# A Flamingo-style gated block: the order of two groups of transposes on TensorE in the batch loop

### What is the reference?

```python
# x (8, 256, 512), ctx (8, 256, 512)
k = layernorm(x)                                   # per token
y = wkv(time_decay, time_first, k, ctx)            # recurrence over 256 tokens; uses exp(k)
x = x + tanh(g_xattn) * y
h = activation_quant(layernorm(x))                 # 127 / max|.| per token, rounded
gate, up = h @ wq_gate.T, h @ wq_up.T              # weights rounded to -1, 0, 1; 512 -> 2048
a = subln(up * relu(gate) ** 2)
x = x + tanh(g_ffn) * (activation_quant(a) @ wq_down.T)   # 2048 -> 512
```

### What does the change do?

In the loop body of TensorE, `turn_xq(nxt, 0)` moves ahead of `turn_exp(third, 1)`. The lists of all other engines stay as they are.

```diff
                 gate_up(b, 1, 2)
                 down(prev, 1)
                 gate_up(b, 1, 3)
+                turn_xq(nxt, 0)
                 turn_exp(third, 1)
-                turn_xq(nxt, 0)
                 turn_q(b, 0, 0)
                 gate_up(nxt, 0, 0)
```

### What did one profiled run look like?

How to read it: one execution, slowest core, us unless ns; L and a number is a source line. 1 busy time by engine, 2 the same in 40 slices (tenths; PEclk the granted TensorE clock), 3 DMA queues, 4 the chain that set the end, 5 groups by cost and what they waited for, 6 DMA issues and landing times.

```text
span 260.4 us, 4104 instructions
## 1 busy us (share of the span) xinstructions
PE 210.1 (81%) x1238; PEld 112.2 (43%) x1238; DVE 226.6 (87%) x376; ACT 234.3 (90%) x378; POOL 209.3 (80%) x281
## 2 busy tenths in 40 slices
PE   0112326596599989998999899989998999999985
PEld 0111212242245544554455445544654445444544
DVE  5888989999999999999999999999988866595681
ACT  5589999999999999999999999999999989798930
POOL 1305999989999988998899889989987899989720
PEclk9999999979999999999999999999999999999999
DMA  6999999240003012301140204010101010100112
GB/s 226 393 387 377 387 387 399 87 165 26 0 0 89 35 44 78 105 20 63 60 122 0 87 37 122 3 40 0 43 0 42 0 44 1 40 3 0 40 43 81
DMA packets 15637, 26.54 MB, mean 102 GB/s; under 512 B 896, under 2 KB 5376, under 8 KB 15488
## 3 DMA queue, kind: packets, MB, share of 16 engines
q1 hardware_dynamic: 15328, 26.22, 28.5%
q10 hardware_dynamic: 288, 0.07, 0.1%
HBM read 22.09 MB, written 4.19 MB: 101 GB/s over the span
## 4 chain that ended last, share of the span: by engine, by line
PE 64%; POOL 17%; DMA 5%; issue 4%; SPq 3%; DVE 3%; ACT 2%; POOLq 0%; DVEq 0%
PE ps_out L445 18%; PE ps_gu L405 18%; PE ps_gu L413 17%; PE ps_turn_q L431 5%; DMA v_in<-ctx_v 5%; POOL stage_b L1312 4%; POOL wu L1362 3%; SPq L288 3%; PE ps_y L375 2%; POOL ratio L1294 2%; PE ps_wkv L366 2%; POOL stage_b L1354 2%; POOL wg L1362 1%; ACT xq_t L610 1%; PE ps_turn_q L392 1%
## 5 line engine op out<-in xcount | busy, mean ns | idle before, releaser
L1312 POOL TENSOR_TENSOR stage_b<-stage_b,subln_b 128x512 f32<-128x512 f32 x63 | 80.1, 1290 | 0.6
L405 PE MATMUL ps_gu<-wg,xq_t 128*128 128x512 bf16 x256 | 67.4, 387 | 5.6 <-DVE stage_b L923 4.2
L413 PE MATMUL ps_gu<-wu,xq_t 128*128 128x512 bf16 x256 | 67.2, 386 | 1.3 <-POOL wu L1362 1.1
L445 PE MATMUL ps_out<-wd,stage_q 128*128 128x512 f16 x240 | 54.3, 379 | 0.4 <-DVE out_sb L1001 0.4
L923 DVE TENSOR_TENSOR stage_b<-ps_gu,relu_sq 128x512 f32<-128x512 f32 x64 | 43.6, 683 | 9.7 <-ACT relu_sq L642 7.5
L638 ACT ACTIVATE relu_sq<-ps_gu 128x512 f32<-128x512 f32 x64 | 37.8, 593 | 3.7 <-PE ps_gu L405 3.6
L642 ACT ACTIVATE relu_sq<-relu_sq 128x512 f32<-128x512 f32 x63 | 39.3, 628 | 0.6
L413 PEld LDWEIGHTS ps_gu<-wu,xq_t 128*128 128x128 bf16 x256 | 25.3, 100 | 33.2 <-issue 2.2
L928 DVE TENSOR_REDUCE am<-stage_b 128x1 f32<-128x2048 f32 x15 | 34.1, 2274 | 3.4 <-POOL stage_b L1312 3.4
L864 DVE TENSOR_TENSOR_SCAN hist<-decay_row,ps_wkv 128x1024 f32<-128x1024 f32 x16 | 36.5, 2279 | 0.2
L620 ACT ACTIVATE stage_q<-ps_turn_q 128x1024 f16<-128x1024 f16 x31 | 31.7, 1021 | 5.4 <-PE ps_turn_q L431 4.5
(11 more groups left out here) (111 smaller groups left out, 345.3 us busy)
## 6 DMA issues: line engine op xcount, KB each, us to landing
x_in<-x SPq DMA_DIRECT2D x8, 512.0 KB, 3.7
v_in<-ctx_v SPq DMA_DIRECT2D x8, 512.0 KB, 4.5
stage_a<-w_gate_t SPq DMA_DIRECT2D x4, 1024.0 KB, 11.9
stage_b<-w_up_t SPq DMA_DIRECT2D x4, 1024.0 KB, 14.1
out<-out_sb SPq DMA_DIRECT2D x15, 256.0 KB, 2.1
stage_q<-w_down_t SPq DMA_DIRECT2D x2, 1024.0 KB, 14.4
stage_a<-w_down_t SPq DMA_DIRECT2D x2, 1024.0 KB, 9.0
subln_b<-subln SPq DMA_DIRECT2D x1, 1024.0 KB, 12.4
```

The source lines that it names most:

```text
L405: last = pe.matmul(gate_bank(g)[:, :], xq_t[:, b.parity, k, s * P:(s + 1) * P], wg[:, k, j * CH:(j + 1) * CH], start=(k == 0), stop=(k == ...
L413: last = pe.matmul(up_bank(g)[:, :], xq_t[:, b.parity, k, s * P:(s + 1) * P], wu[:, k, j * CH:(j + 1) * CH], start=(k == 0), stop=(k == KT ...
L445: last = pe.matmul(ps_out[:, :], q_t[:, s, m, :], wd[:, m, :], start=(m == 0), stop=(m == IT - 1))
L1312: pool.tensor_tensor(act_g[:, s, c], act[:, s, c], subln_b[:, c], ALU.mult).then_inc(act_g_done, 1)
```

### How long did it take before?

| what | value |
|---|---|
| time, median of 3 | 262.36 us (262.31 to 262.39) |
| profiled execution, its own time | 262.24 us |
| its span | 260.4 us |
| busy: TensorE, VectorE, ScalarE, GpSimd | 210.1, 226.6, 234.3, 209.3 us |
| mean granted TensorE clock | 0.993 |
| period of the loop (start of one `evict_xq` to the next) | 25.65 us |
| busy in 122.05:147.69: TensorE, VectorE, ScalarE, GpSimd | 24.87, 24.71, 24.95, 23.32 us |

### What was expected?

The prediction took every engine that matters as nearly full, TensorE's gain being eaten by later exponentials through VectorE and GpSimd. It summed 262.36 - 0.1 (loop) - 0.2 (loop end) = 262.1 us, range 261.3 to 262.9 us.

### What happened to the run time?

The edit hardly moved the run time (-0.16%).

| | median | lowest to highest | runs |
|---|---|---|---|
| kernel before | 262.14 us | 261.44 to 262.50 | 22 |
| changed kernel | 261.69 us | 261.14 to 262.44 | 22 |

The ratio is 0.9984, 95% interval 0.9978 to 0.9990: faster by 0.42 us (0.26 to 0.58). The profiled execution took 261.69 us, its span is 259.9 us (before 260.4 us).

A forecast was written before the change was run, and what follows sets the result against it.

The forecast's parts named there:

- The copy of the tile (L610) moves by 0.26 to 0.33 us: ScalarE's copy of the quantised tile was to start 0.26 to 0.33 us earlier, shortening TensorE's 0.78 us stop.
- The exponentials come 0.22 us later: Their transposes on TensorE finish about 0.22 us later; VectorE's product with v, starting right on them, has no slack.
- The delay passes to GpSimd nearly whole: VectorE's scale maximum ends 0.15 us before GpSimd's kappa, handover costs about 0.12 us; nearly the whole 0.2 us passes on.
- ScalarE's squares come about 0.24 us sooner: Before the next batch's gate matmuls, earlier squares leave about 0.2 us of room, which the delayed exponentials eat up.
- The loop gains 0.0 to 0.05 us per batch: Net gain expected in the steady loop after the exponentials' delay; entered as 0.1 us in the sum.
- About 0.25 us once, at the end of the loop: One-off gain where the loop ends and no delayed work follows; entered as 0.2 us in the sum.
- The whole 0.3 us per batch of TensorE: TensorE's shorter stop taken alone: about 0.3 us for each of five batches, 1.5 us; faster overall had chance 0.33.
- The strongest rival: The 0.22 us delay goes round VectorE and GpSimd whole in five batches: 263.4 us; slower overall had chance 0.20.

### Why was the prediction nearly right?

**The main cause.** The changed kernel is only 0.42 us faster because what TensorE gains is taken back. Turning the tile first cuts TensorE's stop by 0.38 us a batch (0.78 to 0.40 us). But it turns the exponentials 0.22 us later, and VectorE, which asks for them at once, waits. That delay reaches kappa, a factor that GpSimd works out from VectorE's scale maximum, and comes back to TensorE as waits of 0.31 us, so that the period of the loop falls only from 25.65 to 25.57 us. With the transposes of the exponentials issued twice, which made VectorE's product with v a further 0.45 us late, the period rose by 0.44 us to 26.01 us and the time to 263.63 us; with VectorE given other work in place of its wait, the period fell to 25.34 us and the time to 260.61 us.

Below, starts are counted from L1001, the final scaling on VectorE behind the down projection.

**The copy of the tile (L610) moves by 0.26 to 0.33 us, and TensorE gains about 0.3 us a batch by it.** Nearly: the copy moved from 2.33 to 1.97 us, by 0.36 us, and TensorE's stop shrank by 0.38 us. ScalarE starts the copy 0.09 us before the square ahead of it ends in the record (146.60 + 0.63 against 147.14 us), so that it starts sooner than the idle time of 0.26 us said.

**The exponentials come 0.22 us later and VectorE has no room for it.** Right: the product with v and the scale maximum both start 0.22 us later.

**The delay passes to GpSimd nearly whole.** Right: kappa starts 0.22 us later. The handover took 0.15 us here (151.49 + 0.19 to 151.83 us), forecast as 0.12 us. The Trainium skill, page "Perfetto Trace Analysis", section "DVE / Act Engine Instruction (TENSOR_ADD, Activation, etc)", says that an instruction's semaphore is seen by the others only some time after its reported end; by that rule the trace agrees, with these 0.15 us.

**ScalarE's squares come about 0.24 us sooner and leave room, which the delay eats up.** Right: the first product of the next batch (L923) starts 12.57 us after L1001 in both kernels. Before, it waited for ScalarE's square, which ended at 157.90 us; in the changed kernel it follows VectorE's own chain.

**The loop gains 0.0 to 0.05 us per batch.** This term was mis-sized: it is 0.07 us, 0.28 us over the four periods in place of about 0.1 us. As a balance, TensorE gained 0.38 us where about 0.3 us was forecast, and lost 0.31 us. The timelines of VectorE show where the 0.07 us comes from, first of the kernel before, then of the changed one:

```profile
157.93 0.69 DVE L923 TENSOR_TENSOR stage_b<-ps_gu,relu_sq 128x512 f32<-128x512 f32 x1
158.59 0.70 DVE L855 TENSOR_TENSOR ps_wkv<-ps_wkv,v_in 128x512 f32<-128x512 f32 x1
159.20 0.74 DVE L884 SCALAR_TENSOR_TENSOR x<-ps_y,tanh_g,x_in 128x512 f32<-128x512 f32 x1
```

```profile
157.74 0.68 DVE L923 TENSOR_TENSOR stage_b<-ps_gu,relu_sq 128x512 f32<-128x512 f32 x1
158.34 0.69 DVE L855 TENSOR_TENSOR ps_wkv<-ps_wkv,v_in 128x512 f32<-128x512 f32 x1
158.94 0.74 DVE L884 SCALAR_TENSOR_TENSOR x<-ps_y,tanh_g,x_in 128x512 f32<-128x512 f32 x1
```

From the first product to the residual it was 1.27 us, and is now 1.20 us. Before, the product with v of the other half (L855) started 0.66 us behind it, just as the exponentials of that half were turned (TensorE's group ran from 157.96 to 158.56 us); elsewhere VectorE follows such a product after 0.60 us. TensorE now comes to them sooner against VectorE, and that small lateness is gone. It was too short to stand in brackets as idle time, and I had not looked for it. The stretch is 1.27 us in both kernels that turn the tile last (the second is the kernel before with VectorE's two products swapped), and 1.20 us in all four that turn it sooner. That the late exponentials cause it is read from these starts, and no run changes them alone. The same 0.07 us fits what the two faster kernels showed (both groups of transposes turned early, or VectorE's products swapped in the changed kernel): from 12.57 us the first product came down to 12.32 and 12.35 us, by 0.25 and 0.22 us, and the period fell by 0.31 us.

**About 0.25 us once, at the end of the loop, where the delayed work no longer follows.** Right in size, and in part by luck: the stop gave 0.38 us and not about 0.3 us, and the delayed work still followed. Behind the loop TensorE waits 0.27 us for GpSimd before the transposes of y, and this takes 0.14 us back, which leaves 0.24 us. With the 0.28 us this makes 0.52 us. The last step starts 0.57 us sooner; the other 0.05 us was there before the loop (gate matmuls at 82.03 for 82.08 us). The spans differ by 0.5 us.

**262.1 us from 262.36 us.** The forecast step was 0.26 us, the measured one 0.42 us. The sum took the 0.25 us as 0.2 us; with 0.25 us it gives 262.0 us. The kernel before had a median of 262.14 us over the 22 runs beside the changed one, 0.22 us under the three that the forecast started from; that shift accounts for about half of the 0.4 us between 262.1 us and the measured 261.69 us.

**The two sides.** The whole 0.3 us per batch of TensorE would have needed the exponentials to have room; they have none. The strongest rival was a whole 0.22 us of loss in each of five batches (five times 0.22 us make 263.46 us, where 263.4 us was written). It would have needed VectorE's chain alone to set the loop before; there TensorE's stop set it. In the kernel before, the swap of VectorE's two products did nothing that is clear of the noise (262.13 us for 262.26 us, interval of the ratio 0.9986 to 1.0004).

Two ways lead from the delayed kappa to TensorE: GpSimd's division to the transposes of y, and VectorE's products to the gate matmuls. TensorE waits on both, 0.27 us and then 0.04 us. The profile's chain of work that ended last goes by the first (in the changed kernel from GpSimd's product at 155.40 us to the transposes of y at 158.04 us), and no run parts them. That kappa can't come sooner than about 6.4 us after L1001 by GpSimd's own list is seen in the kernel with both groups turned early: there the scale maximum came 0.19 us earlier than before, but kappa only 0.04 us.

### What carries over to other kernels?

Where two groups of transposes on one busy engine feed two consumers, moving one to the front makes the other late by the time that the first takes in the stream (0.22 us here, where its row says 0.39 us, as the groups overlap). Look at both consumers, and at whether the second has work that it can do first: here one swapped pair on VectorE turned a gain of 0.42 us into one of about 1.65 us. Take one event of the loop as zero and lay the starts of both traces side by side from it: the step at which their difference changes is the one that gives or takes. Two edits can be worth little each and much together, when each alone leaves one of two nearly equal chains as it was.

The Trainium skill, page "Perfetto Trace Analysis", section "Identifying the Most-Contended Engine", says to optimise the engine of the highest occupancy first; TensorE and the DMA it judges by other measures. Among VectorE, ScalarE and GpSimd that is ScalarE (90% of the span, 24.95 of 25.65 us in the loop); the runs differ from it here, as 0.31 us a batch came from the order on TensorE and VectorE, with ScalarE's list untouched.

### What did the runs show of the hardware that was not expected?

In the warm-up the profiled execution of the changed kernel had more of a lower TensorE clock than that of before. The windows of the changed kernel; the columns are the stretch, its length, the busy time of TensorE, its weight loads, VectorE, ScalarE and GpSimd, then the granted clock as a share of full speed:

```profile
60.00:65.00 5.00, 2.93 (x12) 0.92 (x11) 4.97 (x8) 4.94 (x6) 4.72 (x7) 0.92 0.00 0
65.00:70.00 5.00, 4.62 (x20) 2.39 (x18) 4.96 (x10) 5.00 (x11) 4.74 (x5) 0.73 0.00 0
```

Before, both stretches were at 1.00. These means lie between the two levels, 1.2 and 2.4 GHz, so part of each stretch ran at the lower one; TensorE had been busy for 2.93 of the 5 us in the first of them (2.78 before, without a fall). In the two stretches together TensorE was busy for 7.55 us (before, 5.63 us), which is 1.9 of the 3.7 us by which its busy time over the span grew (213.8 for 210.1 us). It cost nothing that can be seen: the gate matmuls that start at 82.08 us in the kernel before start at 82.03 us in the changed one, and VectorE was busy for 4.97 and 4.96 of the 5 us. Nor is it shown to be the change's doing: from execution to execution the mean granted clock went from 0.987 to 1.000 in the kernel before and from 0.985 to 1.000 in the changed one.
